# Unit 0's first pass of a cross attention computed between the last value products of the projection before it

## What was changed

In `project`, the last product's 4 groups use two banks in turn instead of four; after the matmuls of k = 0, 1, 2 of each group one tile of unit 0's first pass is computed (`tile`), and VectorE takes its maximum ahead of the group's eviction. The maxima stay in memory for `attention`, which then begins with their split and turn. Wo is loaded during the context stage into memory of its own instead of at the start of the attention, and ScalarE splits it before it copies the turned maxima. Only units 0 and 1 have their queries loaded ahead, each behind its keys, instead of units 0 to 2 behind unit 0's keys. The rows of -1 of the third slot are set in unit 1 instead of at the start of the block, the bias is added to the rows after Wo's low part, and ScalarE waits for that addition only at its eighth exponential block.

```diff
+        self.weights_loaded = sem("weights_loaded") if self.outside else None
+        self.tile_at = self.query_bottom - 64
...
+        tiles_ahead = early is not None and early.tiles_done
+        if tiles_ahead:
+            assert not is_t[N - 1] and early.tile_at >= early.query_bottom - 64 and early.heads == 2 and early.queries == FIRST
+            ps_first = core.psum("ps_first", [P, 2, CH])
+            tile_banks = [ps_first[:], ps_y[:, 2:4, :]]
...
+        def bank_of(n, g):
+
+            return g % 2 if tiles_ahead and n == N - 1 else g
...
+                if early and n == N - 5:
+                    sp.wait_ge(x_done, (CHUNKS - 1) * KT)
+                    sp.dma_start(early.weights_stage[:], early.weights.rearrange("(k p) n -> p k n", p=P)).then_inc(early.weights_loaded, 16)
...
                     early.load(sp, m)
-                    if m == 0:
-                        sp.wait_ge(t_stored[1], keys_done * 32)
-                        for u in range(early.SLOTS):
-                            early.load_queries(sp, u, mats[3].outputs, early.q_st)
+                    early.load_queries(sp, m, mats[3].outputs, early.q_st)
...
+            def tile(i):
+
+                if i == 0:
+                    pe.wait_ge(early.q_loaded[0], 48)
+                if i % 6 == 0:
+                    pe.wait_ge(early.k_loaded_of(0, i // 6), 48)
+                wait_from(pe, tile_done, i - 1)
+                for j in range(2):
+                    key = i % 2 * 1024 + j * CH
+                    mm = nc.tensor.matmul(tile_banks[i % 2][:, j, :], early.q_st[0:3 * HD, 0, i // 2 * P:(i // 2 + 1) * P],
+                                          early.slots[0][0:3 * HD, i // 6, key:key + CH], start=True, stop=True)
+                mm.then_inc(tile_ready, 1)
...
-                    wait_from(pe, y_done, 4 * n + g + 1 - KEPT)
+                    if tiles_ahead and n == N - 1:
+                        pe.wait_ge(y_done, 4 * n + max(g - 1, 0))
+                    else:
+                        wait_from(pe, y_done, 4 * n + g + 1 - KEPT)
...
-                            to = ps_y[:, g, :]
+                            to = ps_y[:, bank_of(n, g), :]
                         for i, (stationary, moving) in enumerate(pairs):
                             mm = nc.tensor.matmul(to, stationary, moving, start=(k == 0 and i == 0), stop=(k == KT - 1 and i == 2))
+                        if tiles_ahead and n == N - 1 and k < 3:
+                            tile(3 * g + k)
...
+                        if tiles_ahead and n == N - 1:
+                            for i in range(3 * g, 3 * g + 3):
+                                dve.wait_ge(tile_ready, i + 1)
+                                nc.vector.reduce_max(early.maxima[:, i:i + 1], tile_banks[i % 2].rearrange("p a b -> p (a b)"), AX.X).then_inc(
+                                    tile_done, 1)
                         dve.wait_ge(y_ready, 4 * n + g + 1)
                         block = place_of(n) * RW + g
-                        nc.vector.tensor_tensor(mats[m].outputs[:, block, :], ps_y[:, g, :], b_row[:, v, :], ALU.add).then_inc(y_done, 1)
+                        nc.vector.tensor_tensor(mats[m].outputs[:, block, :], ps_y[:, bank_of(n, g), :], b_row[:, v, :], ALU.add).then_inc(y_done, 1)
...
+    AHEAD = int(bool(keys and keys.tiles_done))
+    assert not AHEAD or NS == 12 and HALVES == 2 and G == 2
+    uses = [("tile", 0, n) for n in range(NS) if not AHEAD] + [("turn", 0)]
...
+        if keys.weights is not None:
+            assert pair_above
+            w_stage = [keys.weights_stage[:]]
...
-                sp.dma_start(stage, weights.rearrange("(k p) n -> p k n", p=P)).then_inc(there, 16)
+                if keys.weights is None:
+                    sp.dma_start(stage, weights.rearrange("(k p) n -> p k n", p=P)).then_inc(there, 16)
...
-            for slot in range(SLOTS):
-                if slot >= early_minus:
-                    keys.set_minus_ones(pool, slot)
-            pool.wait_ge(keys.minus_done, SLOTS)
-            pool.wait_ge(b_loaded, 16)
-            nc.gpsimd.tensor_tensor(y, y, b_row.unsqueeze(1).broadcast_to([P, tiles, D]), ALU.add).then_inc(biased, 1)
+            minus_ahead = SLOTS - 1 if early_minus == SLOTS - 1 else SLOTS
+            for slot in range(early_minus, minus_ahead):
+                keys.set_minus_ones(pool, slot)
+            pool.wait_ge(keys.minus_done, minus_ahead)
+            if keys.weights is None:
+                pool.wait_ge(b_loaded, 16)
+                nc.gpsimd.tensor_tensor(y, y, b_row.unsqueeze(1).broadcast_to([P, tiles, D]), ALU.add).then_inc(biased, 1)
...
             for i, (_, hi, lo) in enumerate(to_split):
                 pool.wait_ge(w_hi_done, i + 1)
                 nc.gpsimd.tensor_tensor(lo[:], w_stage[i], hi[:].bitcast(F32), ALU.subtract).then_inc(w_done, 1)
+            if keys.weights is not None:
+                pool.wait_ge(b_loaded, 16)
+                nc.gpsimd.tensor_tensor(y, y, b_row.unsqueeze(1).broadcast_to([P, tiles, D]), ALU.add).then_inc(biased, 1)
             wait_from(pool, w_done, len(to_split))
...
+                    if u == 1 and p == 2 and minus_ahead < SLOTS:
+                        pool.wait_ge(pair_done, n + 1)
+                        wait_quad(pool, max(i for i in range(n // 2) if quad_on(i) == "pool"))
+                        keys.set_minus_ones(pool, SLOTS - 1)
+                        pool.wait_ge(keys.minus_done, SLOTS)
...
-            for i in range(NS + 1):
+            for i in range(1 if AHEAD else NS + 1):
...
+                if u * KB + k == PR - 1:
+                    act.wait_ge(biased, 1)
...
             for i, (_, hi, _) in enumerate(to_split):
-                if i == len(to_split) - 1:
+                if i == len(to_split) - 1 and keys.weights is None:
                     maxima(uses.index(("turn", 0)) % 2, 0)
                 act.wait_ge(w_loaded[i], 16)
                 nc.scalar.activation(hi[:], w_stage[i], ACT.Copy).then_inc(w_hi_done, 1)
-            act.wait_ge(biased, 1)
...
-                dve.wait_ge(s_done, (u + 1) * NS)
-                halves = mx[:, u % 2].rearrange("p (q h) -> p q h", h=HALVES)
+                wait_from(dve, s_done, (u + 1 - AHEAD) * NS)
+                maxima = keys.maxima[:] if AHEAD and u == 0 else mx[:, u % 2]
...
+            if AHEAD:
+                split_maxima(0)
+            for i in range(0 if AHEAD else NS):
...
+        keys0.weights = p["Wo"]
+        keys0.maxima = nc.alloc_sbuf_tensor_at("attn0_early_maxima", [P, 12], F32, offset=keys0.tile_at)
+        keys0.tiles_done = True
...
+        keys0.weights_stage = nc.alloc_sbuf_tensor_at("attn0_early_wo", [P, KT, D], F32, offset=nc.sbuf_top - 4 * KT * D)
```

More of the change, by code:

```diff
@@ L243, in __init__, with k_loaded_of @@
         self.minus_done = sem("minus_done")
+        self.weights_loaded = sem("weights_loaded") if self.outside else None
+        self.tile_at = self.query_bottom - 64
     def at(self, slot):
         return self.bottom + self.size * (self.SLOTS - 1 - slot if self.downwards else slot)
+    def k_loaded_of(self, slot, g):
+        return self.loaded[slot][g]
     def load(self, sp, u):
@@ L273 @@
     minus_set = 0
+    weights = None
+    tiles_done = False
     queries_begun = 0
@@ L497, in project @@
         wiped = core.sem("wiped")
+        tile_ready = core.sem("tile_ready")
+        tile_done = core.sem("tile_done")
         t_stored = [core.sem(f"t_stored{s}") for s in range(KEPT)]
@@ L728, in _ @@
                     mask_tiles.vector_need(dve, t)
-                if mask is not None and n == N - 1:
+                if mask is not None and n == N - (2 if tiles_ahead else 1):
                     mask_tiles.vector_flag(dve)
@@ L856, in attention @@
     LAST = UNITS - 1
-    uses = [("tile", 0, n) for n in range(NS)] + [("turn", 0)]
+    AHEAD = int(bool(keys and keys.tiles_done))
+    assert not AHEAD or NS == 12 and HALVES == 2 and G == 2
+    uses = [("tile", 0, n) for n in range(NS) if not AHEAD] + [("turn", 0)]
     to_come = [(u, n) for u in range(1, UNITS) for n in range(NS)]
@@ L895, in attention @@
             assert nc.sbuf_top == keys.query_bottom
+            if AHEAD:
+                core.sbuf("early_maxima", [P, 16], side="right")
+                assert nc.sbuf_top == keys.tile_at
             q_st = keys.q_st
@@ L972, in attention @@
         y_ready = core.sem("y_ready")
-        w_loaded = [core.sem(f"w_loaded{i}") for i in range(len(to_split))]
+        w_loaded = [keys.weights_loaded] if keys.weights is not None else [core.sem(f"w_loaded{i}") for i in range(len(to_split))]
+        if keys.weights is not None:
+            core.sems.append(keys.weights_loaded)
+            assert keys.weights is wo and len(to_split) == 1
         w_hi_done = core.sem("w_hi_done")
@@ L1251, in _ @@
                 pe.wait_ge(side.lo_done, len(side.ITEMS))
-            pe.wait_ge(s_done, UNITS * NS)
```

(20 more changed lines are left out.)

## The computation

```python
q = (x @ Wq + bq).reshape(b, t, NUM_HEADS, HEAD_DIM)
k = (inp @ Wk + bk).reshape(b, s, NUM_HEADS, HEAD_DIM)
v = (inp @ Wv + bv).reshape(b, s, NUM_HEADS, HEAD_DIM)
attn = jnp.einsum('bthd,bshd->bhts', q, k)
attn = jax.nn.softmax(attn / jnp.sqrt(jnp.float32(HEAD_DIM)), axis=-1)
out = jnp.einsum('bhts,bshd->bthd', attn, v).reshape(b, t, DIM)
x = x + out @ Wo + bo
h = jax.nn.gelu(x @ W1 + b1, approximate=True)
x = x + (h @ W2 + b2)
# second layer: masked self attention, cross attention over the same context, feed forward, with norms
```

## Baseline

| | before |
|---|---|
| median of 3 runs | 874.9 us |
| the profiled execution | 870.02 us, slowest core's span 868.0 us |
| mean granted TensorE clock, cores | 0.914 to 0.924 |
| TensorE, VectorE, ScalarE, GpSimd busy | 88%, 52%, 44%, 49% |
| row maxima of the attentions (VectorE) | 160 x 1217 ns |
| loads of keys into the slots, issue to landing | 9.3 us, 256 KB each |

### Its profile

The page is one execution under the profiler, slowest core; times in us unless marked ns, Lnnn a source line. Parts: engine busy times, 40 slices in busy tenths (PEclk is TensorE's granted clock), DMA queues, the critical chain, the costliest instruction groups (busy, mean ns, idle before and its releaser), DMA issues. The chain is left out here.

```text
span 868.0 us, 11585 instructions; the slowest of 8 cores (855.9 to 868.0 us)
## 1 busy us (share of the span) xinstructions
PE 759.5 (88%) x4419; PEld 516.7 (60%) x4419; DVE 455.0 (52%) x656; ACT 378.8 (44%) x705; POOL 428.5 (49%) x235
## 2 busy tenths in 40 slices
PE   4799999779999999987999897779777999995994
PEld 3578877535444444435889676546544666653783
DVE  2144352267888788615543225525556767514553
ACT  3233331014666666663644321325222566663651
POOL 3420001136778778792345375336455567774350
PEclk9989999957999999998999999779875999999798
DMA  7867555960333223203641546440659254103530
GB/s 194 239 231 183 179 150 97 255 161 1 87 88 75 62 49 75 97 2 46 221 151 45 158 146 146 124 119 1 135 139 242 55 120 112 56 2 66 166 97 28
DMA packets 63454, 99.82 MB, mean 115 GB/s; under 512 B 13216, under 2 KB 38688, under 8 KB 60320
## 3 DMA queue, kind: packets, MB, share of 16 engines
q1 hardware_dynamic: 63392, 99.01, 42.9%
HBM read 76.71 MB, written 22.28 MB: 114 GB/s over the span
## 5 line engine op out<-in xcount | busy, mean ns | idle before, releaser
L1089 POOL TENSOR_TENSOR attn_pair<-attn_prob 128x768 f32<-128x768 f32 (+1 forms) x98 | 198.4, 2032 | 74.2 <-ACT attn_prob L1285 53.5
L1361 DVE TENSOR_REDUCE attn_mx<-sums 128x1 f32<-128x1024 f32 x160 | 190.9, 1217 | 70.9 <-PE sums L1113 70.1
L1285 ACT ACTIVATE attn_prob<-attn_ps_t 128x384 f32<-128x384 f32 (+1 forms) x384 | 181.2, 523 | 106.1 <-PE attn_ps_t L1145 104.2
L1145 PE MATMUL attn_ps_t<-attn_early_q_st,attn_early_k_st 99*128 99x384 f32 (+1 forms) x512 | 138.3, 362 | 10.2 <-ACT attn_prob L1285 7.6
L1145 PEld LDWEIGHTS attn_ps_t<-attn_early_q_st,attn_early_k_st 99*128 99x128 f32 x512 | 81.5, 194 | 105.6 <-ACT attn_prob L1285 87.4
L1113 PE MATMUL sums<-attn_early_k_st,attn_early_q_st 96*128 96x512 f32 x320 | 120.5, 477 | 15.5 <-PEq L462 11.7
L270 POOL MEMSET attn_early_k_st<- 3x4096 f32 (+1 forms) x6 | 31.3, 5218 | 124.5 <-DVE ctx_t_lo L737 100.6
L1113 PEld LDWEIGHTS sums<-attn_early_k_st,attn_early_q_st 96*128 96x128 f32 x320 | 63.8, 223 | 41.6 <-DVE attn_mx L1361 23.3
L737 DVE SCALAR_TENSOR_TENSOR ctx_t_lo<-ctx_ps_y,ctx_b_col,ctx_t_hi 128x512 fp32r<-128x512 f32 (+1 forms) x36 | 26.3, 736 | 75.5 <-ACT ctx_t_hi L700 75.5
L1835 POOL TENSOR_TENSOR ff_w_lo<-feed_attn,ff_w_hi 128x1024 fp32r<-128x1024 f32 x16 | 41.1, 2574 | 47.8 <-ACT ff_w_hi L1774 47.8
L1815 DVE TENSOR_TENSOR ff_h_lo<-ff_h,ff_h_hi 128x384 fp32r<-128x384 f32 (+1 forms) x32 | 34.7, 1084 | 55.7 <-ACT ff_h L1789 55.7
(11 more groups left out here) (237 smaller groups left out, 1419.1 us busy)
## 6 DMA issues: line engine op xcount, KB each, us to landing
attn_early_k_st<-k_hi SPq DMA_DIRECT2D x64, 256.0 KB, 9.3
k_hi<-ctx_t_hi SPq DMA_DIRECT2D x32, 256.0 KB, 3.2
k_lo<-ctx_t_lo SPq DMA_DIRECT2D x32, 256.0 KB, 4.1
attn_early_k_st<-k_lo SPq DMA_DIRECT2D x32, 256.0 KB, 8.8
feed_attn<-in_L_xattn_W SPq DMA_DIRECT2D x16, 512.0 KB, 6.5
feed_attn<-in_L_xattn_w SPq DMA_DIRECT2D x16, 512.0 KB, 4.2
piece_stage<-in_ctx SPq DMA_DIRECT2D x8, 512.0 KB, 3.5
ctx_x<-in_ctx SPq DMA_DIRECT2D x3, 1024.0 KB, 5.1
```

The lines of the kernel that those rows point to most:

```text
L1089: nc.gpsimd.tensor_tensor(pair[:, pair_slot(n), :], prob[:, slot_of(u, 2 * p), :], prob[:, slot_of(u, 2 * p + 1), :], ALU.add).then_inc(pa ...
L1145: mm = nc.tensor.matmul(to, k_slot(slot)[0:ROWS, g, k * P:(k + 1) * P], q_st[0:ROWS, slot, g * queries:(g + 1) * queries], start=True, sto ...
L1285: nc.scalar.activation(prob[:, slot_of(u, k), j * BANK:(j + 1) * BANK], ps_t[:, j, 0:BANK], ACT.Exp, scale=SCALE).then_inc(exp_done, 1)
L1361: nc.vector.reduce_max(mx[:, u % 2, n:n + 1], tile, AX.X).then_inc(s_done, 1)
```

## Forecast, written ahead of the run

Bound by order, not by an engine: maxima complete by 179 instead of 190.5 save 11.5 us, Wo's split costs about 0.5, the memset perhaps 1, less half clock returns perhaps 3: 13 us less, 862 us, range 853 to 874.

## On the chip

Faster: a run takes 0.81% less time than it did.

The kernel takes 868.05 us (median of 20 runs) where it took 873.72 us; the ratio, over undisturbed runs, is 0.9919, 95% interval 0.9895 to 0.9942. That is 0.8%, about 7 us, where 13 were forecast (the medians, taken over all 20 runs, differ by 5.7 us). It falls within 1%, where the largest chance was given to faster by over 1%. The range of 853 to 874 us holds it, but that range was wide enough to hold the time before as well.

The account below looks back on a forecast made before the run.

Parts of the forecast that it names:

- The tiles inside the product cost 5.7 us: Last value product: with the tiles inside, four groups make 16.9 us where they took 11.2, 5.7 us longer.
- The first tile waits about 4 us for the queries: Last value product: unit 0's queries land near 161.3, the product reaches that tile near 157.1, a stall of about 4 us.
- The clock inside the product: Last value product: the sum had no term for a halved clock; only the slower case priced it, at 16 us.
- its strongest way to a slower kernel: The 4 us stall halves the product's clock: about 33 us instead of 17, time about 878; slower by over 1%: 0.11.
- Most of the 6.6 us gap goes: Block boundary: the last key store has landed by the product's end near 178.2, so the next block starts near 179.
- 3 us back from fewer microseconds at half clock after the boundary: Half clock setting in within 170 to 175: fewer PE microseconds at it give perhaps 3 us back.
- 1 us for the memset moved into unit 1: Unit 1: the memset moved there costs perhaps 1 us.

## Review

### Why the prediction was too large by nearly half

The main cause of what was measured: twelve score tiles whose row maxima (1.18 us each on VectorE) had stood alone at the start of the attention, 16.3 us on the slowest core, now run inside a value product in which VectorE had worked 0.69 of every 2.80 us, and the wait at the block boundary for the last key store (3.2 to 6.6 us) passes inside that product. With the tiles moved back and all else kept the kernel took 0.9977 of the time before, with them moved 0.9919; the second pass then started 1.6 us sooner than before, with the tiles moved 5.9 us.

What holds the gain down is the first tile's wait for queries that were sent behind 1.5 MB of keys, and the halved clock of TensorE behind that wait. With nothing but those queries sent earlier the product took 18.7 us on all cores instead of 19.5 to 27.3, and the kernel 0.9875 of the time before, against 0.9921 for the changed kernel on the same chip, 4.0 us. But 4 us of waiting were in the forecast. What it lacked is three terms of about equal size: 3.0 us that were to come back behind the boundary and did not, 2.6 us for the clock inside the product, and 2.5 us of a gap that most cores never had.

Point by point:

- **The tiles inside the product cost 5.7 us: right.** From VectorE's 3 x 1.18 + 0.69 us a group, 16.9 us were forecast. With no wait for queries the product ran 17.1 us (18.7 less 1.56 of waiting for the evictions of the product before).
- **The first tile waits about 4 us for the queries: right in the mean.** All waits in the product were 2.3 to 7.5 us by core, mean 4.4 us, in one profile, and mean 3.3 us in a second. The forecast used a landing of 10.8 us, that of the queries' high parts; the slowest core saw 13.5 us for these and 13.9 for the low parts, which were the last to be waited for. The Trainium skill, page "DMA: Bandwidth & Descriptors", section "Two DMAs through the same engine are not ordered", says that within one queue of one DMA engine descriptors start in order but are pipelined. The trace agrees as far as it goes: queries issued behind six key transfers were the last that the first tile waited for, and once they were sent ahead neither they nor the keys were waited for.
- **The clock inside the product: the step that failed by being left out of the sum.** The wait was priced as 4 us of standing still, and the clock at nothing. It also halved the granted clock, seen at 0.50 from 165 to 170 us on the slowest core, and the product then lost another 1.9 to 3.2 us by core (its length, less 17.1, less its waits; mean 2.6), in the second profile 0.3 to 3.3 (mean 2.0). The prediction had named this as its strongest way to a slower kernel, but as all or nothing, 16 us for the whole product; by the spacing of the matmuls the clock was back 3.7 to 6.5 us after the wait's end on the eight cores. Where matmuls added ahead of the waits filled them, on three cores of one profile, the loss was gone: 20.8 us with 3.7 us of added work, clock 1.00 throughout the product. Without them 22 of 24 cores, in three profiles, lost 1.8 us or more. The page "TensorE: Matmul & The Clock Gate" of the Trainium skill, in "Part 1: The HAM clock gate", says that the throttled state is the default and activity lifts it. Inside the product the rows agree (0.50 behind the wait, 1.00 again under dense matmuls); behind the boundary the clock stayed at 0.50 from 190 to 200 us with TensorE shown as busy throughout.
- **Most of the 6.6 us gap goes: true, but the size was read off one core.** VectorE now stands 0.33 us between the blocks. But 6.58 us was core 4's gap; the other seven had 3.2 to 5.0, the mean is 4.2. The stretch to the second pass was 36.8 us on that core and 34.3 in the mean. So 2.5 us of the forecast were never there on most cores.
- **3 us back from fewer microseconds at half clock after the boundary: wrong.** The product now runs into the boundary at full clock, but the turn of the maxima leaves TensorE idle for 2.3 and 1.5 us there, and the clock falls again. In both kernels the second pass runs its first 12 us or so at the lower clock (core 4 before: from 193 to 205 us; core 3 after: from 190 to within 200 to 205). From unit 0's row copy to unit 1's took 26.8 us before and 27.1 after. The half clock that did go lay under the twelve tiles, and those were paced by VectorE's maxima of 1.18 us each: TensorE waited for them, 0.19 us ahead of every four matmuls.
- **1 us for the memset moved into unit 1: nothing.** From unit 1's row copy to unit 2's took 23.9 to 24.0 us in both kernels.

Together: 13 forecast, less 2.6 (clock in the product), less 2.5 (gap), less 3.0 (clock behind it), plus 1.0 (memset) is 5.9 us. The stretch from the key product to the second pass got shorter by 5.9 us in that profile; in the second, where the waits and the clock cost less, by 7.6; the kernel by about 7.

Wo's early load is not a gain by itself but the condition for one. With Wo loaded at the block's start again, unit 0's first exponential came 9.9 us after the row copy instead of 1.6, and the kernel was at 0.9969 of the time before (0.9937 to 1.0002), so nearly all of the gain was gone. In the old order that transfer had lain under the twelve tiles.

What stays open: why two cores with the same waits of 1.56 and 0.67 us lost 0.3 and 3.1 us behind them, and why the waits differ so from core to core (0.5 to 4.7 us for the queries in the same kernel). In both profiles of the changed kernel the two cores with the longest waits moved the fewest GB/s between 150 and 160 us, all at a DMA share near 1 (138 and 150, then 185 and 187, where the cores with the shortest waits moved 250 to 285), but no run varied that by itself. Nor was it tried to keep TensorE busy across the boundary, where all these kernels lose clock for 10 us or more.

### What to carry to other kernels

When work is moved forward into a busy stage, list every input it needs and when that input lands, and send ahead what is small and ready early: 0.3 MB of queries behind 1.5 MB of keys cost about 4 us, waits and clock together, and sending one unit's queries before the keys got it back. Price a wait of TensorE as the wait plus the matmuls that may run at half clock behind it, here 0.3 to 3.3 us behind waits of 2.1 to 7.5. Ask which engine paced the stretch at half clock before counting its end as a gain. Read a gap from all cores before putting it in a sum: the slowest core of one execution owes its place in part to the very gap that is being read.

### What the runs showed of the hardware that was not expected

- With the queries sent earlier, a wait of 1.56 us in an otherwise dense product cost nothing beyond itself on any of 16 cores (two executions), and the clock stayed 1.00 on all of them from 150 to 170 us. In the changed kernel the same wait followed by three matmuls and another wait of 0.70 us let it fall (mean 0.70 over the next 5 us) and cost 1.8 us more than the waits. With Wo loaded late, 1.56 and then 0.30 us cost 1.8 us too, while 1.57 and 0.68 us cost 0.3 us at a clock of 1.00, and 1.56 and 0.67 us cost 3.1 us. So whether such short waits let the clock fall, and for how long, is not told by their length; what else it depends on no run shows.
- The clock comes back at different speed. Behind the wait in the product it was back 3.7 to 6.5 us after the wait's end; behind the block boundary it stayed at 0.50 for 10 us and more although TensorE shows as busy for 5.00 of 5.00 us (190 to 200 us on core 3). There the instructions are 384-column products that wait for exponentials, and 512-column ones that wait for maxima; no run tells what of that matters.
